# A sorting stage in steps of five tiles, with key rows broadcast from DRAM

### What is the reference?

```python
def layer0(h, edge_attr, pair):              # h [12500, 32], edge_attr [400000, 16]
    edge_mats = (edge_attr @ W_bond + b_bond).reshape(-1, 32, 32)
    for _ in range(4):
        msg = jnp.einsum('eij,ej->ei', edge_mats, h[dst])
        agg = jax.ops.segment_sum(msg, src, num_segments=12500)
        h = gru_cell(agg, h, W_ih, W_hh, b_ih, b_hh)
    return h

def layer1(x):                               # deg: in-degree by dst
    norm = deg_inv_sqrt[src] * edge_weight * deg_inv_sqrt[dst]
    return jax.ops.segment_sum(x[src] * norm[:, None], dst, num_segments=12500)

x = x + layer0(relu(layernorm(x)), ...)
x = x + layer1(relu(layernorm(x)))
```

### Which lines change?

The counting stage also transposes the source keys on TensorE, 25 matmuls in f32 and 25 in bf16, copies them out on ScalarE and stores them to DRAM by tile (`keys_d`, `lo_d_s`). The sorting stage then loads, for every iteration, the 3200 keys (f32) and the 3200 low keys (bf16) as one row broadcast to all 128 partitions. From them ScalarE builds the transposed one-hots directly, five tiles in an operation, and VectorE counts earlier edges of the same source straight from the loaded row; the tile transposes, `psame` and `row_of` are gone. The stage steps by five tiles: `nextb` holds five tables side by side (490 columns), updated by six products of 490 columns a step, `nextf` is copied in batches of two, two and one tiles, and VectorE multiplies and reduces 490 elements at a time instead of 98 with an accumulator. VectorE builds each kind of one-hot for a whole iteration in one operation, its constant operand in PSUM. ScalarE makes the rows of an iteration in the fourth step of the next one, and so they are scattered one iteration later.

Lines marked `-` are left out below where the functions above show them.

```diff
...
+                    sp.wait_ge(s_turned, NKT + NLT)
+                    sp.dma_start(keys_d.rearrange("(i w) -> i w", i=IT1), keys_t[0:IT1].rearrange("i u p -> i (u p)")).then_inc(s_tab, 16)
+                    sp.dma_start(lo_d_s.rearrange("(i w) -> i w", i=IT1), lo_t[0:IT1].rearrange("i u p -> i (u p)")).then_inc(s_tab, 16)
...
+                    for n in range(NKT):
+                        act.wait_ge(s_turn, n + 1)
+                        u, m = n * KT, min(KT, J1 - n * KT)
+                        act.copy(keys_t[0:IT1, u:u + m, :], pkt[n % 2][0:IT1, 0:m, :]).then_inc(s_turned, 1)
+                    for n in range(NLT):
+                        act.wait_ge(s_turn, NKT + n + 1)
+                        u, m = n * LT, min(LT, J1 - n * LT)
+                        act.copy(lo_t[0:IT1, u:u + m, :], plt[n % 2][0:IT1, 0:m, :]).then_inc(s_turned, 1)
...
+                    pe.wait_ge(s_split, 1)
+                    for n in range(NKT):
+                        if n >= 2:
+                            pe.wait_ge(s_turned, n - 1)
+                        for u in range(n * KT, min(J1, n * KT + KT)):
+                            last = pe.transpose(pkt[n % 2][0:IT1, u - n * KT, :], key_fl[:, :, u], ident_f[:])
+                        last.then_inc(s_turn, 1)
+                    for n in range(NLT):
+                        if n >= 2:
+                            pe.wait_ge(s_turned, NKT + n - 1)
+                        for u in range(n * LT, min(J1, n * LT + LT)):
+                            last = pe.transpose(plt[n % 2][0:IT1, u - n * LT, :], lo_s[:, 0:IT1, u], ident_b[:])
+                        last.then_inc(s_turn, 1)
...
+                S = 5
+                NS = J1 // S
+                BATCHES = ((0, 2), (2, 4), (4, S))
+                NB3 = len(BATCHES)
...
+                key_row = [sb(f"key_row{b}", [P, P * J1]) for b in range(2)]
+                lo_row = [sb(f"low_key_row{b}", [P, P * J1], BF16) for b in range(2)]
+                dist3 = [sb(f"distance3_{b}", [P, S, P], BF16) for b in range(2)]
+                ot_f = [sb(f"ot_f{b}", [P, J1, P]) for b in range(2)]
...
+                o_bd = sb("o_bd", [P, 2 * J1 + S, HB], BF16)
+                neg_part = sb("neg_part", [P, 1])
+                nfs = [sb(f"next_free{k}", [P, HB]) for k in range(NB3)]
+                junk = [sb(f"junk{j}", [P, 2, P], BF16) for j in range(S)]
+                prod_b = sb("earlier_times_bucket", [P, S, HB])
+                prod_l = sb("slots_times_bucket", [P, S, HB])
...
+                plook = [pb(f"plook{k}", [P, 512]) for k in range(2)]
+                pcon = pb("constants_psum", [P, 4, P])
...
                 def _(sp):
+                    def low_keys(it, b):
+                        sp.wait_ge(s_ot, it * NS + NS)
+                        hold(sp)
+                        sp.dma_start(lo_row[b][:], lo_d_s[bass.ds(it * EI, EI)].unsqueeze(0).broadcast_to([P, EI])).then_inc(s_lo[b], 16)
                     def load(it, b, i):
+                        low_keys(it, b)
+                        e = bass.ds(it * EI, EI)
+                        sp.wait_ge(s_rp, it * NS + NS)
+                        hold(sp)
+                        sp.dma_start(key_row[b][:], keys_d[e].unsqueeze(0).broadcast_to([P, EI])).then_inc(s_kr[b], 16)
                         sp.wait_ge(s_row, it + 1)
-                        e = bass.ds(it * (P * J1), P * J1)
+                        hold(sp)
...
+                    pe.matmul(bank(nextb), ident_f[:], starts[:].unsqueeze(1).broadcast_to([P, S, HB]), start=True, stop=False,
+                              skip_group_check=True).then_inc(s_init, 1)
+                    def body(it, b, i, first):
+                        for s in range(NS):
+                            t = it * NS + s
+                            at = b * J1 + s * S
+                            if s == 0:
+                                pe.wait_ge(s_obd, it + 1)
+                            if first and s == 0:
+                                for r in range(1, S):
+                                    pe.matmul(nextb[:, r * HB:SW], ones_b[:], dst_tiles(0, S - r), start=False, stop=False, skip_group_check=True)
+                            else:
+                                pe.wait_ge(s_bxr, t)
+                                was = at - S if s or b else 2 * J1 - S
                                 hold(pe)
...
+                                pe.matmul(nextb[:, 0:SW], rest_b[:], dst_tiles(was, S), start=False, stop=False, skip_group_check=True)
+                                for r in range(1, S):
+                                    pe.matmul(nextb[:, 0:SW], ones_b[:], dst_tiles(was + r, S), start=False, stop=False, skip_group_check=True)
+                            pe.matmul(nextb[:, 0:SW], before_b[:], dst_tiles(at, S), start=False, stop=False,
                                       skip_group_check=True).then_inc(s_bx, 1)
...
+                            if s == 0:
+                                pe.wait_ge(s_oh, it * 2 + 2)
+                            pe.wait_ge(s_ot, t + 1 + 2 * NS)
+                            for k, (j0, j1) in enumerate(BATCHES):
+                                pe.wait_ge(s_nf, t * NB3 + k + 1)
+                                hold(pe)
+                                for j in range(j0, j1):
+                                    last = pe.matmul(nextf[:, 0:HB], o_lo[b][:, s * S + j, :], o_hi[b][:, s * S + j, :], start=False, stop=False,
+                                                     skip_group_check=True)
+                                last.then_inc(s_add, 1)
+                                if k == 0:
+                                    pe.wait_ge(s_lr, t + 1)
+                                    hold(pe)
+                                for j in range(j0, j1):
+                                    last = pe.matmul(plook[(b + s) % 2][:, j * HB:(j + 1) * HB], ot_f[b][:, s * S + j, :], nfs[k][:],
+                                                     start=True, stop=True, skip_group_check=True)
+                            last.then_inc(s_look, 1)
+                    pairs_after_first(pe, IT1, body)
...
+                    def transposed(it, b, i, s):
+                        t = it * NS + s
+                        if s == 0:
+                            act.wait_ge(s_lo[b], i * 16 + 16)
+                        by_tile = lo_row[b][:].rearrange("l (u p) -> l u p", u=J1)
+                        act.wait_ge(s_abs, t + 1)
+                        act.activation(dist3[s % 2][:], by_tile[:, s * S:(s + 1) * S, :], ACT.Abs, bias=neg_part[:, 0:1], scale=1.0).then_inc(s_abs, 1)
+                        act.wait_ge(s_abs, t + 2)
...
+                    def take_keys(it, b):
+                        for n, key in enumerate((lo_s, hi_s, hi_d)):
+                            last = act.copy(key_v[b][:, n, :], of(key, it))
+                        last.then_inc(s_kv, 1)
+                    def make_row(it, b, i):
                         act.wait_ge(s_ld[b], i * 48 + 48)
                         act.wait_ge(s_sc[b], i * (16 * J1))
                         act.copy(row[b][:, :, 0:KA], at_[b][:])
                         act.copy(row[b][:, :, W_WEIGHT], wt[b][:])
                         act.copy(row[b][:, :, W_DST].bitcast(I32), di[b][:])
                         act.add(row[b][:, :, W_LO_D], of(lo_d, it), 1.0).then_inc(s_row, 1)
...
+                    def body(it, b, i, first):
+                        for s in range(NS):
+                            for k in range(NB3):
+                                c = (it * NS + s) * NB3 + k
+                                act.wait_ge(s_add, c)
+                                if s == 0 and k == 1:
+                                    take_keys(it + 1, 1 - b)
+                                act.copy(nfs[k][:], nextf[:, 0:HB]).then_inc(s_nf, 1)
+                            transposed(it + 1, 1 - b, i + b, s)
+                            if s == NS - 2 and not first:
+                                make_row(it - 1, 1 - b, i + b - 1)
+                    pairs_after_first(act, IT1, body)
+                    make_row(IT1 - 1, (IT1 - 1) % 2, (IT1 - 1) // 2)
...
+                    c0(dve.tensor_scalar(pcon[:, 0, :], iota1_f[:], -1.0, None, ALU.add))
+                    c0(dve.memset(pcon[:, 1:3, :], 1.0))
+                    c0(dve.tensor_copy(pcon[:, 3, :], after_b[:]))
...
+                        dve.wait_ge(s_kv, it + 1)
+                        dve.scalar_tensor_tensor(out=key_f[b][:], in0=key_v[b][:, 1, :], scalar=float(P), in1=key_v[b][:, 0, :],
+                                                 op0=ALU.mult, op1=ALU.add).then_inc(s_kf, 1)
+                    def equal(out, n, width, key):
+                        return dve.tensor_tensor(out, pcon[:, 0, 0:width].unsqueeze(1).broadcast_to([P, n, width]),
+                                                 key.unsqueeze(2).broadcast_to([P, n, width]), ALU.is_equal)
```

(131 more changed lines are left out.)

47 lines of the change are left out of this document (8 added, 39 removed).

### Where does the old version spend its time?

The page is one execution under the profiler, slowest core; times in us unless marked ns, Lnnn a source line. Parts: engine busy times, 40 slices in busy tenths (PEclk is TensorE's granted clock), DMA queues, the critical chain, the costliest instruction groups (busy, mean ns, idle before and its releaser), DMA issues. The chain is left out here.

```text
span 36773.8 us, 292435 instructions
## 1 busy us (share of the span) xinstructions
PE 14947.8 (41%) x72221; PEld 11417.7 (31%) x72222; DVE 10800.3 (29%) x36209; ACT 7584.8 (21%) x24111; POOL 20335.6 (55%) x21003
## 2 busy tenths in 40 slices
PE   3355555555344443444443444444444430000059
PEld 3333333333233333333333333333333320000059
DVE  8655555555222222222222222222222221000024
ACT  9644444444111111111111111111111110000000
POOL 0133333333666665666665666665666657777730
PEclk6555555555677766777776777776776765555555
DMA  3000000000111111111111111111111111111111
GB/s 119 3 9 9 9 9 9 9 9 8 25 25 25 25 24 22 24 25 24 25 24 22 25 24 25 25 23 23 25 25 25 24 22 42 40 40 40 40 33 40
DMA packets 1766513, 937.48 MB, mean 25 GB/s; under 512 B 1174551, under 2 KB 1669316, under 8 KB 1757636
## 3 DMA queue, kind: packets, MB, share of 16 engines
q0 software_dynamic: 671776, 327.90, 5.6%
q1 hardware_dynamic: 523940, 533.80, 5.0%
q10 hardware_dynamic: 570240, 70.85, 1.2%
HBM read 650.58 MB, written 280.42 MB: 25 GB/s over the span
## 5 line engine op out<-in xcount | busy, mean ns | idle before, releaser
L959 POOL DMA_INDIRECT h_rows<-h_table,rec x13824 | 13075.4, 946 | 7200.4 <-issue 4082.4
L1107 PE MATMUL outer<-a_masked,h_by_quarter 128*128 128x136 f32 x27648 | 5234.3, 361 | 11548.0 <-DVE h_by_quarter L1000 7431.3
L1107 PEld LDWEIGHTS outer<-a_masked,h_by_quarter 128*128 128x128 f32 x27648 | 4900.2, 262 | 12087.5 <-issue 11074.0
L1153 ACT COPY outer_sums<-outer 128x272 f32<-128x272 f32 x6912 | 2525.9, 389 | 17395.7 <-issue 7439.6
L736 POOL DMA_INDIRECT edges_by_node<-row,place x3125 | 3001.5, 960 | 4663.7 <-issue 4603.7
L1376 POOL DMA_INDIRECT messages_by_bucket<-ms,ix x3456 | 3680.1, 1065 | 1192.2 <-issue 1170.8
L993 DVE TENSOR_TENSOR a_masked<-rec,gates 128x2176 f32<-128x2176 f32 x864 | 2089.1, 2418 | 7048.8 <-remote 4004.3
L1000 DVE TENSOR_TENSOR h_by_quarter<-h_rows,gates 128x2048 f32<-128x2048 f32 x864 | 1974.9, 2286 | 7054.9 <-DMA h_rows<-h_table,rec 7019.7
L1083 PE MATMUL msg_psum<-outer_sums,w_bond_blocks 128*128 128x512 f32 x7344 | 3631.6, 642 | 0.0
L555 PE MATMUL plook<-next_free,ot_f 128*128 128x98 f32 x6250 | 2226.8, 460 | 0.0
L1083 PEld LDWEIGHTS msg_psum<-outer_sums,w_bond_blocks 128*128 128x128 f32 x7344 | 1549.2, 222 | 1541.8 <-issue 1541.6
(11 more groups left out here) (250 smaller groups left out, 19002.6 us busy)
## 6 DMA issues: line engine op xcount, KB each, us to landing
h_rows<-h_table,rec POOLq DMA_INDIRECT x13824
rec<-edges_by_node SPq DMA_DIRECT2D x1080, 168.0 KB
carry_flags<-carry_flags SPq DMA_DIRECT2D x270, 256.0 KB
chunk_sums<-scan_t ACTq DMA_DIRECT2D x864, 64.0 KB
g_of_rows<-g_of_every_chunk SPq DMA_DIRECT2D x216, 256.0 KB
messages_by_bucket<-ms,ix POOLq DMA_INDIRECT x3456
mr<-messages_by_bucket SPq DMA_DIRECT2D x202, 264.0 KB, 2.6
messages_by_bucket<-zeros SPq DMA_DIRECT2D x33, 1600.0 KB, 40.4
```

The source lines that it names most:

```text
L959: pool.indirect_dma_start(out=hb[j][:, u, :], out_offset=None, in_=ht, in_offset=bass.IndirectOffsetOnAxis(ap=rec[j][:, u, W_DST:W_DST + 1 ...
L1107: last = pe.matmul(pt[g % RING][:, at:at + KC], hq[j % 2][:, u, :, :].rearrange("p q d -> p (q d)"), am[j % 2][:, u, :, :].rearrange("p k ...
L1153: act.copy(ts[b][:, :, at:at + w].rearrange("p k (u c) -> p u k c", c=CPT), pt[g % RING][:, 0:GPB * KC].rearrange("p (u k c) -> p u k c", ...
```

### What were the times without the change?

| What | Value |
|---|---|
| Time, median of 3 | 36768.53 us (36762.01 to 36780.32) |
| Profiled execution: its own time, its span | 36775.54 us, 36773.8 us |
| Share of the span: TensorE, VectorE, ScalarE, GpSimd | 41%, 29%, 21%, 55% |
| Stretch 5000 to 7000 us, of 2000 us: TensorE, VectorE, ScalarE, GpSimd busy | 1029.79, 1008.81, 881.86, 792.42 us |
| The same stretch: granted TensorE clock, DMA share, data moved | 0.50, 0.05, 9 GB/s |
| Stretch 0 to 400 us: DMA share, data moved | 0.71, 274 GB/s |
| Look-up matmul `plook` (L555, 128x98, f32), and `nextf` (L553), 2000 to 9000 us, mean | 460 ns, 263 ns |
| Reading VectorE's accumulator behind L701; one step of the place chain (L645) | 141 ns, 180 ns |

### Faster or slower?

Change in run time: -3.5%.

The changed kernel takes 35462.93 us (median of 8 runs, 35438.57 to 35481.06), the kernel before 36767.28 us: a ratio of 0.9645, with a 95% interval of 0.9635 to 0.9656. The gain is 1304 us; 2325 us were forecast, and the time lies above the range.

The account below looks back on a forecast made before the run. Hand-overs were taken to set the pace, then VectorE: 39.3 us and about 3 us of hand-overs make 42.5 us an iteration. Saving 18.6 us in each of 125 iterations takes 36768 to about 34440 us, range 33800 to 35100 us.

Parts of the forecast that it names:

- the 61.1 us of an iteration for hand-overs: Sorting stage: hand-overs between TensorE and VectorE, once round for each tile, set the pace of 61.1 us for 25 tiles.
- the 31.3 us of GpSimd's scatter: Sorting stage: GpSimd needs only 31.3 us an iteration for its 25 scatters, which stay hidden while it waits.
- 18.6 were forecast: Sorting stage: each iteration falls from 61.1 to 42.5 us, a loss of 18.6 us, 2325 us over 125 iterations.
- VectorE as the next limit: Sorting stage: with five rounds of 25, VectorE becomes the limit, with 39.3 us of work an iteration.
- the counting of earlier edges: VectorE in the sorting stage: 0.36 us and 0.14 us of accumulator read for 128 elements, in the 13.8 us an iteration.
- Four operations of 490 elements: VectorE in the sorting stage: 0.65 us each, four a step, five steps, 13.0 us an iteration.
- The 3 us of hand-overs: Sorting stage: about 3 us of hand-overs an iteration on top of VectorE's 39.3 us, making 42.5 us.
- The broadcast key rows: Sorting stage: 2.5 MB of broadcast keys an iteration, some 9 us at 274 GB/s, are loaded ahead.
- The counting stage: Transposes ahead of the sorting stage cost about what the dropped construction of `row_of` gives back.
- The strongest way to slower: Sorting stage: TensorE's 30 and VectorE's 39.3 us don't overlap, 69.3 us an iteration, about 37780 us; slower has chance 0.03.
- The 30 us of TensorE: Sorting stage: TensorE's products, adds and look-ups take 30 us an iteration, below VectorE and partly behind it.

### Why the gain came out at half: the scatter was not hidden

- **Main cause.** The forecast took the 61.1 us of an iteration for hand-overs, one round a tile, and the 31.3 us of GpSimd's scatter for hidden behind them. That step failed. While the 25 indirect DMAs run, engines that wait for TensorE go on up to 23 us after the recorded end of its product in the changed kernel, and up to 19 us in the kernel before; in the changed kernel without the scatter ScalarE's copies do so within 0.04 us. With the scatter left out, an iteration of the kernel before takes 33.5 us instead of 61.1, and of the changed kernel 33.1 instead of 51.1. So nearly 28 us of the old iteration came with the scatter, and 18 us of the new one still do. That the kernel would get faster came true, but not for the reason given: the saved hand-overs are worth next to nothing where no scatter runs.
- **Where the 51.1 us come from.** In the changed kernel the scatter of one iteration starts when its places are made, in the last step of the next. Mostly 4 or 5 of the 15 copies of `nextf`, one for each round of TensorE and ScalarE, pass during the 31.3 us of a batch; the next follows some 4 us behind it, and the rest needs about 16 us until new places start the next batch: 31.3 + 4 + 16. In the kernel before only 4 of 25 copies pass in a batch, and the other 21 take 30 us. So the change gains about 10 us an iteration, where 18.6 were forecast, because a larger part of an iteration gets through beside the scatter and less is left behind it. An estimate from the pace without the scatter agrees: 10.5 of 15 rounds in 33.1 us are 23 us (20 measured), 21 of 25 in 33.5 us are 28 us (30 measured). Why 4, or 4 to 5, pass is not shown; with `nextf` copied once a tile in the changed kernel, 7 or 8 of 25 do. In the loop by itself the change gains next to nothing: without the scatter the two sorting stages take 4370 and 4303 us, 67 us apart, while with it they are 1232 us apart.
- **What the stall is tied to.** In the changed kernel, with the same rows of 84 bytes stored in order by plain DMAs, an iteration takes 33.1 us from SyncE's queue and 33.2 us from GpSimd's own. With SyncE's stores and GpSimd writing numbers to SBUF for 74% of the time, it takes 35.7 us and no long wait returns. What remains is the indirect DMA; in the kernel before only leaving the scatter out was tried. That its rows are scattered over DRAM is not needed for late releases: the gather stage behind the sorting stage, which the change leaves alone, reads rows of DRAM into SBUF by indirect DMAs, and there, in the changed kernel, ScalarE and VectorE start for instance 7.9 us after the recorded end of TensorE's last product (24506.24 + 2.02 us):

```profile
24506.24 2.02 PE L1190 MATMUL outer<-a_masked,h_by_quarter 128*128 128x136 f32 x16
...
24516.16 0.39 ACT L1236 COPY outer_sums<-outer 128x272 f32<-128x272 f32 x1 [3.16 <-remote]
24516.16 2.42 DVE L1076 TENSOR_TENSOR a_masked<-rec,gates 128x2176 f32<-128x2176 f32 x1 [18.42 <-remote]
```

No run left these gathers out. Open are which part of an indirect DMA does it (the places read from SBUF, for one), and whether the product itself or only its signal is late.

- **VectorE as the next limit: right only where no scatter runs, with a smaller sum.** The forecast was 39.3 us of VectorE's work an iteration; 32.2 us were measured. With the scatter VectorE is busy for 63% and sets no pace; without it it is busy for 97% and sets the pace at 33.1 us. The term that was too large is the counting of earlier edges, put at 13.8 us: records overlap, and five counts with their accumulator reads take 1.6 us a step (5015.27 to 5016.87 us in VectorE's timeline), 8.0 us an iteration. Four operations of 490 elements start 0.58 us apart at best, not 0.65. The 3 us of hand-overs, which came from no row, are 0.9 us without the scatter (33.1 - 32.2). So the sum was 9.4 us too large (42.5 against 33.1 us), and the stall that it left out is 18.0 us: the two errors partly cancel, by luck, so that 42.5 us came out 8.6 us short of 51.1 and not 18.
- **The broadcast key rows: right.** No wait for them shows in the sorting stage, at 58 GB/s with the scatter and 81 GB/s without.
- **The counting stage: wrong sign.** The added transposes and copies were put at about no cost on balance. The stage ended 86 us earlier. In the kernel before, ScalarE's first operation stood in the counting loop, and a table load with it, once in two iterations: 62 loads of 1283 ns, 79.5 us. ScalarE is idle for only some 9 us of that loop, so the loads lengthen it. The changed kernel's key copies stand ahead of the loop, and one load is left. The loads of the two kernels, before and after, up to 1460 and 1380 us:

```profile
L305 ACT ACT_TABLE_LOAD x62 | 79.5, 1283 | 46.9 <-DVEq L280 45.8
```

```profile
L322 ACT ACT_TABLE_LOAD x1 | 1.3, 1283 | 0.8 <-PEq L1545 0.8
```

The 61 loads that are gone make 78.2 of the 86 us. The Trainium skill, "ScalarE: Activation LUTs", Step-by-step: what each stage is for (Table-load gate), says that the compiler places a load right before the operation whose table set isn't active, and gives about 2.7 us with its drain. This trace agrees on the place and shows 1.28 us for a load by itself.

- **The strongest way to slower**, TensorE's and VectorE's work one after the other in each step, did not happen: without the scatter their busy times overlap (1308 and 1940 of 2000 us). The 30 us of TensorE were too many as well: 20.9 us an iteration were measured, and 21.6 without the scatter. The forecast took its rows at a granted clock of 0.50; from 5000 to 7000 us the changed kernel had 0.64 on average, and where it was 1.00 (4999.1 to 5000.0 us) its products of 490 columns start 0.21 us apart, not 0.41. The end given for this case was 13 us off: 125 times 8.2 us more are 37793 us.

### What carries over to other kernels?

Before a slow loop is put down to hand-overs, look at what another queue does during its long waits: if they fall together with indirect DMAs, and are ended by a release with no recorded sender, a kernel without those DMAs shows in one run what the loop costs by itself. Here that pace was 33.5 us before and 33.1 us after, so work on the loop could only gain what passes beside the scatter, and a scatter without the stall would be worth more than everything that was changed inside the loop. Work for ScalarE ahead of a loop can also take a table load out of it.

### What did the runs show that was not expected?

- GpSimd's indirect DMAs of 128 rows, 1.27 us apart, come with releases of TensorE to ScalarE and VectorE that are up to 23 us late, while TensorE goes on 0.4 us after a copy of ScalarE. With plain DMAs from the same engine, 0.54 us each, they are not late. In the gather stage, beside indirect DMAs that read DRAM, they are late too (7.9 us in the rows above).
- Beside number writing of GpSimd, six of VectorE's ten one-input steps in the place chain (TENSOR_SCALAR and CAST), on 25 elements a partition in SBUF, take 375 to 855 ns on average instead of 170 to 196. The other four keep their time (180 ns), and so do steps of that size with two inputs (176 to 214 ns), sums over 490 elements in SBUF (658 to 663 ns) and operations with an operand in PSUM (3480 ns for 3200 elements). The Trainium skill, "Advanced Engine Details and Errata", Mode Summary, says that VectorE's second SBUF port is shared with GpSimd, and that GpSimd's instructions and VectorE's two-port ones block each other. These rows agree for those six steps; beside the scatter the slowest of them keeps its 180 ns.
- An operation of VectorE with an accumulator is shorter than its two records: 342 and 83 ns on record, 0.27 us from one to the next.
